# A four-layer conditioned transformer on eight cores: block transfers of the third layer's attention on two DMA queues, and a tile cleared behind the maxima

## The diff under test

The 36 transfers from the stage tiles are shared: SyncE issues those for the partition groups 0 and 1, GpSimd those for the groups 2 and 3, each in the same order of chunks and with semaphores of its own (`c_loaded`, `c_loaded_pool`). All who waited for the transfers now wait for both. On VectorE the clearing of `heads_n`, with the wait for all transfers in front of it, moves from ahead of the eight maxima to behind them.

```diff
@@ -167,7 +167,7 @@
 C_BLOCKS = [c_chunk_blocks(e) for e in range(C_CHUNKS)]
-C_PIECES = [16 * GROUP * sum(b[0] == what for blocks in C_BLOCKS for b in blocks) for what in range(3)]
+C_PIECES = [16 * GROUP // 2 * sum(b[0] == what for blocks in C_BLOCKS for b in blocks) for what in range(3)]
 NEG_ROW = HD + MASKS
@@ -448,6 +448,7 @@
         c_half1_staged = sem("c_half1_staged")
         c_masks_loaded = sem("c_masks_loaded")
         c_loaded = [sem(f"c_loaded_{x}") for x in "qkv"]
+        c_loaded_pool = [sem(f"c_loaded_pool_{x}") for x in "qkv"]
         c_pads_ready = sem("c_pads_ready")
         c_turned_ready = sem("c_turned_ready")
         c_values_done = sem("c_values_done")
@@ -564,7 +565,7 @@
                     sp.wait_ge(c_half1_staged, e + 1)
                     for what, h0, n, r0 in C_BLOCKS[e]:
                         tile = (c_q, c_k, c_v)[what]
-                        for g in range(GROUP):
+                        for g in range(GROUP // 2):
                             sp.dma_start(tile[TILE_HEADS * g:TILE_HEADS * g + HD, h0:h0 + n],
                                          stage[e][r0:r0 + HD * n, g * QUARTER:(g + 1) * QUARTER]).then_inc(c_loaded[what], 16)
                 sp.wait_ge(c_max_done, TT)
@@ -735,8 +736,17 @@
                 pool.wait_ge(wq_chain, 7 * (l + 1))
                 if l == CROSS:
+                    for e in range(C_CHUNKS):
+                        pool.wait_ge(c_half0_staged, e + 1)
+                        pool.wait_ge(c_half1_staged, e + 1)
+                        for what, h0, n, r0 in C_BLOCKS[e]:
+                            tile = (c_q, c_k, c_v)[what]
+                            for g in range(GROUP // 2, GROUP):
+                                pool.dma_start(tile[TILE_HEADS * g:TILE_HEADS * g + HD, h0:h0 + n],
+                                               stage[e][r0:r0 + HD * n, g * QUARTER:(g + 1) * QUARTER]).then_inc(c_loaded_pool[what], 16)
                     pool.wait_ge(c_loaded[2], C_PIECES[2])
+                    pool.wait_ge(c_loaded_pool[2], C_PIECES[2])
                 load(0)
                 load(1)
@@ -847,6 +857,7 @@
                     nc.scalar.copy(dst, src).then_inc(c_values_done, 1)
                 for what in range(3):
                     act.wait_ge(c_loaded[what], C_PIECES[what])
+                    act.wait_ge(c_loaded_pool[what], C_PIECES[what])
                 for n in range(TT + 3):
                     if n < TT:
@@ -1075,16 +1086,17 @@
                         nc.vector.memset(cross_v[:, HD:BLOCKS * VW:VW], 1.0).then_inc(c_pads_ready, 1)
                         nc.vector.memset(cross_v[:, BLOCKS * VW:], 0.0).then_inc(c_pads_ready, 1)
-                for what in range(3):
-                    dve.wait_ge(c_loaded[what], C_PIECES[what])
-                nc.vector.memset(heads_n[:], 0.0).then_inc(dve_chain, 1)
-                step()
-
                 for r in range(TT):
                     dve.wait_ge(c_max_ready, r + 1)
                     bank = 4 * (r % 2)
                     nc.vector.reduce_max(cross_neg[:].rearrange("p (g b) -> p g b", g=GROUP)[:, :, 4 * r:4 * r + 4],
                                          ps[:, bank:bank + 4].rearrange("p g (b c) -> p g b c", c=P), AX_X, negate=True).then_inc(c_max_done, 1)
+                for what in range(3):
+                    dve.wait_ge(c_loaded[what], C_PIECES[what])
+                    dve.wait_ge(c_loaded_pool[what], C_PIECES[what])
+                nc.vector.memset(heads_n[:], 0.0).then_inc(dve_chain, 1)
+                step()
+
                 for n in range(1, TT + 3):
                     if n <= TT:
@@ -1382,6 +1394,7 @@
                         pe.wait_ge(c_max_done, TT - 1 if r < 4 else TT)
                         if r == 0:
                             pe.wait_ge(c_loaded[2], C_PIECES[2])
+                            pe.wait_ge(c_loaded_pool[2], C_PIECES[2])
                         for x in range(4):
                             ins = nc.tensor.transpose(ps[:, r, x * P:(x + 1) * P], block_of(c_v, 0, 4 * r + x, P), ident[:])
                         ins.then_inc(c_turned_ready, 1)
@@ -1399,7 +1412,9 @@
                             part(e, n)
                     pe.wait_ge(c_masks_loaded, 32 * GROUP)
                     pe.wait_ge(c_loaded[0], C_PIECES[0])
+                    pe.wait_ge(c_loaded_pool[0], C_PIECES[0])
                     pe.wait_ge(c_loaded[1], C_PIECES[1])
+                    pe.wait_ge(c_loaded_pool[1], C_PIECES[1])
                     for r in range(TT):
                         if r == 0:
```

## What the kernel has to compute

```python
def _L2_cond_ref(x, c, qkv_w, qkv_b, proj_w, proj_b, fc1_w, fc1_b, fc2_w, fc2_b, ada_w, ada_b):
    N, T, D, H = (32, 256, 288, 16)
    ...
    def _attention(x, qkv_w, qkv_b, proj_w, proj_b):
        n, t, d = x.shape
        scale = DH ** (-0.5)
        qkv = x @ qkv_w + qkv_b
        qkv = qkv.reshape(n, t, 3, H, DH)
        q, k, v = (qkv[:, :, 0], qkv[:, :, 1], qkv[:, :, 2])
        attn = jnp.einsum('nthd,ntkd->nthk', q * scale, k)
        attn = jax.nn.softmax(attn, axis=-1)
        out = jnp.einsum('nthk,ntkd->nthd', attn, v)
        out = out.transpose(0, 2, 1, 3).reshape(n, t, d)
        return out @ proj_w + proj_b
    ...
    x = x + gate_msa * _attention(_modulate(_layernorm(x), shift_msa, scale_msa), qkv_w, qkv_b, proj_w, proj_b)
    x = x + gate_mlp * _mlp(_modulate(_layernorm(x), shift_mlp, scale_mlp), fc1_w, fc1_b, fc2_w, fc2_b)
    return x
```

## Baseline

| | before |
|---|---|
| median of 3 runs, us | 1061.44 |
| lowest and highest, us | 1053.43, 1062.66 |
| profiled execution: its own time, us | 1061.36 |
| its span on the slowest core (core 4), us | 1059.6 |
| spans of the 8 cores, us | 1043.4 to 1059.6 |
| granted TensorE clock, share of full speed, slowest core | 0.916 |
| busy over the span | PE 86%, DVE 62%, ACT 47%, POOL 19% |
| 725.5 to 743.7 us (projections): PE, DVE busy; clock | 16.50, 5.02 us; 1.00 |
| 743.7 to 761.9 us: PE, DVE busy; clock | 3.84, 0.83 us; 0.68 |
| 762 to 782 us (maxima): PE, DVE busy; clock | 16.94, 17.79 us; 0.52 |
| 785 to 830 us (attention proper): PE, DVE busy; clock | 38.73, 16.32 us; 0.89 |

### Profiler output for the unedited kernel

The page is one execution under the profiler, slowest core; times in us unless marked ns, Lnnn a source line. Parts: engine busy times, 40 slices in busy tenths (PEclk is TensorE's granted clock), DMA queues, the critical chain, the costliest instruction groups (busy, mean ns, idle before and its releaser), DMA issues.

```text
span 1059.6 us, 14780 instructions; the slowest of 8 cores (1043.4 to 1059.6 us)
## 1 busy us (share of the span) xinstructions
PE 910.2 (86%) x5883; PEld 564.9 (53%) x5883; DVE 654.9 (62%) x1075; ACT 493.2 (47%) x894; POOL 196.1 (19%) x192
## 2 busy tenths in 40 slices
PE   1857999999888997899999988999389899948977
PEld 1544333333276885433333337887277778835437
DVE  4525999997085575699999428374244655727723
ACT  2302478777633423347777863251025144113733
POOL 2025700000010030760000000000186000306700
PEclk9957999999998998899999989999669999978958
DMA  6165200000060015610000025202332400243100
GB/s 171 59 156 150 69 2 2 2 1 2 4 176 1 1 51 141 159 52 2 2 2 3 1 60 118 22 1 54 103 92 59 114 11 1 58 116 94 36 1 12
DMA packets 22706, 57.13 MB, mean 54 GB/s; under 512 B 4350, under 2 KB 11340, under 8 KB 22637
## 3 DMA queue, kind: packets, MB, share of 16 engines
q1 hardware_dynamic: 18637, 42.53, 16.0%
q0 software_dynamic: 4000, 13.66, 4.6%
HBM read 32.96 MB, written 0.34 MB: 31 GB/s over the span
## 4 chain that ended last, share of the span: by engine, by line
PE 68%; DVE 14%; SPq 7%; DMA 6%; ACT 3%; issue 2%; DVEq 0%; ACTq 0%
PE ps L1321 15%; PE ps L1561 14%; PE ps L1546 11%; PE ps L1516 8%; DVE maxima L1165 5%; PE ps L1654 3%; SPq L603 3%; PE ps L1656 3%; PE ps L1655 3%; SPq L568 3%; PE ps L1307 2%; DMA k_stack<-low 2%; PE ps L1432 2%; ACT prob L919 2%; PE ps L1525 1%
## 5 line engine op out<-in xcount | busy, mean ns | idle before, releaser
L1165 DVE TENSOR_REDUCE maxima<-ps 128x2 f32<-128x1024 f32 x288 | 341.3, 1221 | 93.6 <-PE ps L1516 89.8
L919 ACT ACTIVATE prob<-ps 128x512 f32<-128x512 f32 x576 | 303.1, 600 | 154.6 <-PE ps L1546 152.2
L1561 PE MATMUL ps<-prob,V 128*32 128x512 f32 (+1 forms) x1280 | 180.5, 583 | 0.2 <-ACT prob L919 0.2
L1546 PE MATMUL ps<-q_stack,k_stack 56*128 56x512 f32 x512 | 151.5, 476 | 16.1 <-ACT prob L919 10.4
L1546 PEld LDWEIGHTS ps<-q_stack,k_stack 56*128 56x128 f32 x512 | 66.3, 185 | 146.5 <-ACT prob L919 111.7
L1516 PE MATMUL ps<-k_stack,q_stack 54*128 54x512 f32 x608 | 120.7, 454 | 20.9 <-DMA k_stack<-low 16.3
L1516 PEld LDWEIGHTS ps<-k_stack,q_stack 54*128 54x128 f32 x608 | 58.1, 193 | 65.1 <-DVE maxima L1165 30.8
L938 ACT ACTIVATE hid<-ps 128x512 f32<-128x512 f32 (+1 forms) x63 | 35.7, 567 | 89.9 <-PE ps L1321 78.0
L1654 PE MATMUL ps<-w_hi,hid_hi 128*128 128x288 f32 x234 | 71.3, 305 | 0.0
L1656 PE MATMUL ps<-w_lo,hid_hi 128*128 128x288 f32 x234 | 69.0, 295 | 0.0
L1655 PE MATMUL ps<-w_hi,hid_lo 128*128 128x288 f32 x234 | 69.0, 295 | 0.0
(11 more groups left out here) (165 smaller groups left out, 1451.5 us busy)
## 6 DMA issues: line engine op xcount, KB each, us to landing
ada_tile<-ada_w SPq DMA_DIRECT2D x3, 1944.0 KB
raw<-w_fc POOLq DMA_DIRECT2D x12, 432.0 KB, 4.2
raw<-w_fc POOLq DMA_DIRECT2D x12, 384.0 KB, 5.3
raw<-w_qkv SPq DMA_DIRECT2D x8, 432.0 KB, 11.1
q_stack<-high SPq DMA_DIRECT2D x24, 144.0 KB
k_stack<-high SPq DMA_DIRECT2D x24, 144.0 KB
mods<-mods_scratch SPq DMA_DIRECT2D x3, 864.0 KB, 4.0
raw<-w_fc_x POOLq DMA_DIRECT2D x8, 220.5 KB, 4.5
```

The source lines that it names most:

```text
L919: nc.scalar.activation(prob[:, turn % 2, k], ps[:, u % 3], ACT.Exp, scale=ATTN_SCALE).then_inc(exp_done, 1)
L1165: nc.vector.reduce_max(dst, ps[:, bank:bank + 2], AX_X).then_inc(aux_free, 1)
L1546: ins = nc.tensor.matmul(ps[:, u % 3, j * width:(j + 1) * width], k_of(head, SROWS, slice(kc * P, (kc + 1) * P)), q_of(l, head, SROWS, col ...
L1561: ins = nc.tensor.matmul(ps[TILE_HEADS * j:TILE_HEADS * (j + 1), 7, 0:width], V[:, kc, head * VW:head * VW + TILE_HEADS], prob[:, turn % 2 ...
```

## Expected

SyncE's queue was taken as the bound, with the projections next; maxima 17.7 to 18.7 us earlier, less 1.5 us for competing transfers, left 17 us. Predicted 1044.5 us, range 1037 to 1051.

## Timing with the edit

Faster: a run takes 0.62% less time than it did.

| | before | after |
|---|---|---|
| median of 13 runs each, us | 1061.05 | 1053.72 |
| lowest, us | 1053.43 | 1046.54 |
| ratio to before, 95% interval | 1 | 0.9938 (0.9914 to 0.9963) |
| profiled execution: own time, us | 1061.36 | 1047.59 |
| span of its slowest core, us | 1059.6 (core 4) | 1045.8 (core 2) |

The kernel became 0.62% faster, about 6.6 us of 1061 (3.9 to 9.1 by the interval). The slowest core's time varies by several us from execution to execution, so the last row is the better measure of the stage: it counts from `stage` being first written to the start of the maxima and was read from the timeline of each core. It became 8.0 us shorter.

What follows compares the result with a forecast made beforehand.

Steps and rivals of the forecast that it cites:

- the clearing: On VectorE, ahead of the maxima: moving it alone lets the maxima start near 752.3 us, some 9.6 us earlier.
- the issues: On SyncE and GpSimd: 12 per queue for queries and keys end near 737.9 us; 0.79 us each on GpSimd, like SyncE's.
- The rival that was priced: GpSimd issues at 3.5 us each: maxima start at 775 us, kernel takes 1074 us; slower by over 1% given 0.03.
- what follows shifts as a whole: From the maxima on: the maxima, their row's return and all that follows stay as long and only start earlier.
- with 3.3 us to land they are there at 741.2: Transfers of queries and keys: issued by 737.9 us, they land 3.3 us later, while TensorE works on the last chunk.
- I take off 1.5 us for transfers that compete at twice the rate: Shared transfers: allowance of 1.5 us for competition between both queues, leaving a gain of 17 us.
- the projections: On TensorE: they become the bound, round 0 follows without a gap in 1.1 to 2.2 us, maxima start at 743.2 to 744.2.
- 17.7 to 18.7 us forecast for the stage: Start of VectorE's maxima: 743.2 to 744.2 us instead of 761.90, so 17.7 to 18.7 us earlier, before the 1.5 us allowance.

## Review

### Why the prediction was wrong

The prediction was 1044.5 us (1037 to 1051), with 87% for faster by over 1%. The kernel takes 1053.72 us, 0.62% faster. Below, the stage is the time from VectorE's first copy to `stage` (the first copy) to its first maximum, as the median of the eight cores; it fell from 34.6 to 26.7 us.

**The main cause of the measured outcome.** The gain comes from moving the clearing, and sharing the transfers with GpSimd took a part of it back. With the clearing moved and SyncE issuing all 36 transfers the maxima start 9.7 us earlier and the kernel takes 0.9909 of its time before (0.9863 to 0.9955). With both parts of the change the maxima start only 8.0 us earlier and the ratio is 0.9938. In the mean span of the eight cores the clearing alone saves 9.3 us and both parts 6.5. With the transfers shared and the clearing in its place the ratio is 0.9991 (0.9962 to 1.0021) and the mean span falls by 3.5 us. The reason: sharing brings the last of all 36 transfers home earlier (29.5 us after the first copy instead of 33.3, clearing in its place), but queries and keys later (the first round of scores starts 24.5 us after the first copy in the kernel after and 22.7 before). Once the clearing is out of the way, only queries and keys count.

**Right: the clearing.** It was said that its wait for the values holds the maxima back by 9.6 us. The kernel with that alone measured 9.7 us.

**Right: the issues.** It was said that each queue is done with its 12 issues for queries and keys some 10.5 us after the first copy, and that an issue costs about as much on GpSimd as on SyncE. SyncE's last keys were issued 10.2 us after the first copy, and an issue on GpSimd took 0.63 us. The rival that was priced, issues of 3.5 us on GpSimd, did not occur.

**Right: what follows shifts as a whole.** The maxima took 18.1 us instead of 18.0, and their negated row came back in 5.3 us instead of 5.2. Of the 8.0 us won in the stage, 6.5 us reached the mean span of the cores.

**Wrong: "with 3.3 us to land they are there at 741.2".** This is the step that failed, and with it "I take off 1.5 us for transfers that compete at twice the rate". SyncE's last keys took 13.27 us to land, and queries and keys were there 23.5 us after the first copy instead of about 14. So the projections did not become the bound. The 3.3 us were read from a kernel in which one queue sent everything, its issues paced the traffic and the 16 DMA engines were 42% busy. With GpSimd's queue beside it they were mostly 0.7 to 0.9 busy while queries and keys were under way, and the wait moved from the issue to the landing. Of 17.7 to 18.7 us forecast for the stage, 8.0 came: the term put at 1.5 us was worth about 10.

**What made it so.** Not the amount of data: with ScalarE's queue in place of GpSimd's the last keys landed after 4.04 us, the maxima started 6.3 us earlier than with the change, and the kernel took 1041.8 us, 0.9836 (0.9775 to 0.9898) of the time before. That is a time inside the forecast's range, but by some luck: the stage gained 14.3 us there, and the forecast needed 16 to 17. In 12 us SyncE's queue moved 0.70 MB with GpSimd's at work beside it, and 1.03 MB with ScalarE's. Side by side SyncE's and GpSimd's queues took 18.2 us of the engines in a window of 26; SyncE's and ScalarE's, which the profile calls hardware queues (GpSimd's a software queue), took 12.0 us. Holding back only the values, which both queues push out behind the keys, brought 4.8 of those 6.3 us back. So the keys waited in a backlog that GpSimd's transfers built up on shared engines and that the values lengthened.

Which property of GpSimd's transfers does it is not shown. By itself, with one half of the blocks, SyncE's queue took 6.4 us of the engines and landed 2.83 us behind its issue; GpSimd's took 14.6 us and landed up to 7.2 us behind. But GpSimd's half took only 8.7 us beside SyncE's, so this is no fixed price. Being slow as such is not enough of a cause either: with all 36 transfers on GpSimd's queue the maxima started 23.8 us after the first copy, earlier than with both queues (26.7) and than with SyncE's alone (24.9).

The Trainium skill, page "DMA: Bandwidth & Descriptors", section "SWDGE vs HWDGE vs iDMA", says that transfers issued from GpSimd and those from SyncE or ScalarE feed different internal queues of the same 16 DMA engines, and that an engine takes turns between them, at the boundaries of packets. The trace agrees as far as it goes: GpSimd's larger packets are of 2 KB and more and SyncE's of 1 KB (with GpSimd's transfers held back until SyncE's had landed, 486 of 1153 packets lay between 2 and 8 KB in GpSimd's part and none between 512 B and 2 KB, while all 1890 in SyncE's were under 2 KB), and it was SyncE's transfers that waited longest (13.27 us, GpSimd's 9.2 at most). No run here changed the size of the packets, and whether a packet of the profile is one turn of an engine is not shown, so that the turns are the reason is argued.

**What stays open.** SyncE's 18 transfers show 162 packets under 512 B, nine for each. While its queue catches up alone, the engines' mean busy share stays between 0.5 and 0.7; 9 of 16 is 0.56. The same page of the Trainium skill, in the section "Why a DMA increments its semaphore by 16 and not by 1", says that a transfer runs on the largest number of engines up to 16 that divides the slowest dimension of both sides. With 18 partitions on one side and 18 rows for each head on the other that makes 9, and the trace agrees with its nine small packets. Counted at each instant in which any is under way, packets with data are most often nine at a time with SyncE's queue alone and with SyncE's and ScalarE's together, and sixteen with GpSimd's alone. Nine engines would explain why SyncE's backlog drains no faster. A block shaped for 16 engines was not tried.

### What to carry to other kernels

A queue that is busy from end to end shows its own pace, not that of the DMA engines: its landing lag of 3 us holds only while issues pace the traffic. Before sharing its work, look at what each queue by itself takes of the engines for the same blocks (6.4 us with SyncE's and 14.6 us with GpSimd's here), and prefer a second hardware queue if its engine has room. That number is a warning and not a price: with all the work GpSimd's queue was faster than SyncE's. Before that, look for the wait that asks for more than it needs: moving one clearing of 0.91 us behind the work that did not need it gave the whole gain of this change and more. And ask of a second queue which transfer it brings home earlier: the last of all, or the one that the next step waits for.

### What the runs showed of the hardware that was not expected

- The same 18 transfers of SBUF to SBUF, 1.77 MB, took 2.3 times the DMA engine time from GpSimd's queue alone (14.6 against 6.4 us of 16 engines) although each issue was cheaper on GpSimd (0.63 against 0.78 us). Beside SyncE's queue they took 8.7 us: the median of GpSimd's 4 KB packets was 519 to 534 ns alone and 256 to 294 ns beside SyncE's, while SyncE's 1 KB packets rose from 46 ns to between 78 and 86.
- Two kinds of queues side by side were slower to bring queries and keys home than either kind alone with all transfers: the first round of scores began 24.5 us after the first stage copy with SyncE and GpSimd, 22.7 us with SyncE alone, 21.6 us with GpSimd alone and 18.2 us with the hardware queues of SyncE and ScalarE (medians of the eight cores).
- ScalarE issued 18 transfers between its seven stage copies, at 0.79 us each, and the projections were not delayed: VectorE's copy of the last chunk came 14.6 us after its first, as with the change; ScalarE's own copy of that chunk came 3.1 us behind VectorE's.
